# First attention of a four-layer network: reshape of q and k by DMA in a stage of its own, then 64 heads in one stream with transposed scores

## The diff under test

The stage `attn_b` becomes two.

`qkv_b` (class `Qkv0`, built like `Qkv1`) projects q and k with features on partitions, 12 matmuls of 512 columns for each of 16 groups (8 batches x q, k); DVE multiplies by cosine and sine (`turn`), POOL adds and subtracts and later makes the rest `lo`, ACT rounds (`hi`). SP then stores each group of 1 MB with 8 DMAs to `qk0_d`, and the values of a batch with 4 DMAs to `v0_d`. The DRAM layouts do the reshape. ACT's `hi` of group n waits for the stores of group n - 4, since `out` has four slots. The stage ends when the last store has landed.

`attn_b` then loads each of the 64 heads with five DMAs and runs 256 tiles in one stream without a break at batches. Scores are made twice: once as before, only for DVE's row maximum, and once transposed (`scores_turned`), with two more rows in the contraction that hold minus the maximum (rounded and rest) against ones. exp then needs no bias and already has keys on partitions, so the four transposes of each tile are gone. The row sum comes from a column of ones beside the values. The rest `lo` of the probabilities is made on POOL. Per head there are four transposes of the maxima (`turn_shift`), a DVE copy of two rows (`read_shift`) and two short POOL instructions (`shift`).

```diff
-        class Attn0:
...
+        class Qkv0:
...
+            out = R.take(4, H0, 4, SEQ // H0)
...
+        qk0_d = nc.dram_tensor("qk0_d", (NBATCH, 2, H0, 4, D0 // 2, 8, HT0), F32).ap()
+        v0_d = nc.dram_tensor("v0_d", (NBATCH, H0, 2, HT0, QT0, 2 * D0), F32).ap()
...
+        def qkv0_sync(sp, S):
...
+            for n in range(NG2):
+                b, kind = divmod(n, 2)
+                sp.wait_ge(S["lo"], n + 1)
+                for c in range(8):
+                    rows = slice(c * D0 // 2, (c + 1) * D0 // 2)
+                    sp.dma_start(qk0_d[b, kind, :, :, :, c, :].rearrange("h a i s -> i (h a) s"),
+                                 A.out[rows, n % 4].rearrange("i h a s -> i (h a) s").bitcast(F32)
+                                 ).then_inc(S[f"st{n % 4}"], 16)
+                if kind == 1:
+                    sp.wait_ge(S["v_lo"], 2 * (b + 1))
+                    for odd in range(2):
+                        for c2 in range(2):
+                            rows = slice(odd * HT0, (odd + 1) * HT0)
+                            sp.dma_start(v0_d[b, odd::2, c2].rearrange("t s j d -> s t (j d)"),
...
+        def qkv0_gpsimd(pool, S):
...
+            for n in range(NG2 + 1):
+                at = n % 3
+                if n % 2 == 1 and n // 2 + 2 < NBATCH:
+                    pool.wait_ge(S["xn"], n // 2 + 2)
+                    ln_gpsimd(pool, S, n // 2 + 2)
+                if n < NG2:
+                    pool.wait_ge(S["by_sin"], n + 1)
+                    nc.gpsimd.tensor_tensor(A.by_cos[:, at, 0], A.by_cos[:, at, 0], A.by_sin[:, at, 1], ALU.subtract
+                                            ).then_inc(S["sum"], 1)
+                    nc.gpsimd.tensor_tensor(A.by_cos[:, at, 1], A.by_cos[:, at, 1], A.by_sin[:, at, 0], ALU.add
+                                            ).then_inc(S["sum"], 1)
+                if n:
...
+                    nc.gpsimd.tensor_tensor(A.out[:, slot, :, 2:4], full, A.out[:, slot, :, 0:2].bitcast(F32),
+                                            ALU.subtract).then_inc(S["lo"], 1)
...
+            def hi(n):
+                at, slot = n % 3, n % 4
+                act.wait_ge(S[f"st{slot}"], 128 * (n // 4))
+                act.wait_ge(S["sum"], 2 * (n + 1))
...
+        class Attn0:
...
+            NQ, NV, NP, NPT = 6, 7, 4, 5
...
+        LS0, LA0 = 8, 13
...
+        def attn0_gpsimd(pool, S):
...
+            def shift(n):
+                pool.wait_ge(S["s_read"], S_ITEM[QT0 * n + QT0 - 1] + 1)
...
+                nc.gpsimd.tensor_copy(to[:, :, A.NM].bitcast(F32R), m).then_inc(S["shift_hi"], 1)
+                pool.wait_ge(S["shift_hi"], n + 1)
+                nc.gpsimd.tensor_tensor(to[:, :, A.NM + 1], m, to[:, :, A.NM], ALU.subtract).then_inc(S["shift"], 1)
+
+            for g in range(NG0 + LS0 + 3):
+                e = g - LS0 - 3
+                n, i = divmod(g, QT0)
+                if i == 0 and 1 <= n <= NH0:
+                    shift(n - 1)
+                if 0 <= e < NG0:
+                    pool.wait_ge(S["pT_hi"], e + 1)
+                    pool.wait_ge(S["av"], max(e - A.NPT + 1, 0))
+                    nc.gpsimd.tensor_tensor(A.pT_lo[:, e % A.NPT], A.prob[:, e % A.NP],
+                                            A.pT_hi[:, e % A.NPT].bitcast(F32), ALU.subtract).then_inc(S["pT_lo"], 1)
...
+                    act.wait_ge(S["pT_lo"], max(e - A.NP + 1, 0))
+                    nc.scalar.activation(A.prob[:, e % A.NP], A.sT_ps[:, e % 2], ACT.Exp).then_inc(S["prob"], 1)
...
+            for g in range(NG0 + TAIL0):
+                if g < NG0:
+                    scores(g)
+                n, i = divmod(g, QT0)
+                if i == 2 and 1 <= n <= NH0:
+                    turn_shift(n - 1)
+                if 0 <= g - LS0 < NG0:
+                    scores_turned(g - LS0)
+                if 0 <= g - LA0 < NG0:
+                    values(g - LA0)
+                n, i = divmod(g - LA0 - 3, QT0)
+                if i == QT0 - 1 and 0 <= n < NH0:
+                    turn_o(n)
...
-        for name, stage in (("ffn_a", routed), ("attn_b", attn0), ("ffn_c", routed_again), ("ffn_d", fp4),
+        for name, stage in (("ffn_a", routed), ("qkv_b", qkv0), ("attn_b", attn0), ("ffn_c", routed_again), ("ffn_d", fp4),
```

More of the change, by code:

```diff
@@ new lines, in qkv0_tensor, with transpose_x, group, values @@
+        def qkv0_tensor(pe, S):
+            A = Qkv0
+            def transpose_x(b):
+                pe.wait_ge(S["xn"], b + 1)
+                pe.wait_ge(S["xT_lo"], KD * b)
+                for k in range(KD):
+                    for t in range(TT):
+                        last = nc.tensor.transpose(A.xT_ps[:, k, t * P:(t + 1) * P],
+                                                   A.xn[:, b % 2, t, k * P:(k + 1) * P], ident[:, :])
+                last.then_inc(S["xT_ps"], 1)
+            def group(n):
+                b, kind = divmod(n, 2)
+                if n >= 2:
+                    pe.wait_ge(S["by_sin"], n - 1)
+                if kind == 0:
+                    pe.wait_ge(S["xT_lo"], KD * (b + 1))
+                for part in range(2):
+                    cols = slice(kind * D + part * P, kind * D + (part + 1) * P)
+                    for k in range(KD):
+                        last = matmul3(A.ab_ps[:, n % 2, part], A.w_hi[:, k, cols], A.w_lo[:, k, cols],
+                                       A.xT_hi[:, b % 2, k, :], A.xT_lo[:, b % 2, k, :], k == 0, k == KD - 1)
+                last.then_inc(S["ab_ps"], 1)
+            def values(b):
+                pe.wait_ge(S["v_lo"], 2 * b)
+                for t in range(TT):
+                    cols = slice(t * P, (t + 1) * P)
+                    for k in range(KD):
+                        out_, first, last = A.v_ps[:, t, :], k == 0 and t % 2 == 0, k == KD - 1
+                        hi, lo = A.xT_hi[:, b % 2, k, cols], A.xT_lo[:, b % 2, k, cols]
+                        w_hi, w_lo = A.w_hi[:, k, 2 * D:], A.w_lo[:, k, 2 * D:]
+                        nc.tensor.matmul(out_, hi, w_hi, start=first, stop=False, skip_group_check=True)
+                        nc.tensor.matmul(out_, hi, w_lo, start=False, stop=False, skip_group_check=True)
+                        done = nc.tensor.matmul(out_, lo, w_hi, start=False, stop=last, skip_group_check=True)
+                done.then_inc(S["v_ps"], 1)
@@ L1033, in attn0_tensor @@
                     for t in range(2):
[L1034 removed]
+                        last = nc.tensor.transpose(psum[:, 2 + i, k * D + t * P:k * D + (t + 1) * P],
                                                    A.raw[:, i, t, k * P:(k + 1) * P], ident[:, :])
                 last.then_inc(S["w_ps"], 1)
[L1037 to L1043 removed]
@@ L1156, in attn0_tensor @@
-            batch(0, True, False)
-            with pe.Fori(1, NBATCH - 1) as b:
-                batch(b, False, False)
-            batch(NBATCH - 1, False, True)
-            for part in range(4):
-                mix(NBATCH - 1, part)
+            transpose_x(0)
+            pe.wait_ge(S["sel"], 4)
+            for j in range(2):
+                for e in range(2):
+                    last = nc.tensor.transpose(A.wo_ps[:, j * D + e * P:j * D + (e + 1) * P], A.wo_sel[:, e, j],
+                                               ident[:, :])
@@ new lines, in qkv0_tensor @@
+            last.then_inc(S["w_ps"], 1)
+            pe.wait_ge(S["w_lo"], 4)
+            for b in range(NBATCH):
+                group(2 * b)
+                if b + 1 < NBATCH:
+                    transpose_x(b + 1)
+                group(2 * b + 1)
+                values(b)
+        class Attn0:
+            R = Layout(rounded, 0, R_ELEMS)
+            F = Layout(plain, 0, F_ELEMS)
+            NQ, NV, NP, NPT = 6, 7, 4, 5
+            NM = 96
+            wo_hi, wo_lo = R.take(2, D), R.take(2, D)
+            q, k = R.take(NQ, SEQ), R.take(NQ, SEQ)
+            v = R.take(NV, QT0, 2 * D0 + 2)
+            pT_hi, pT_lo = R.take(NPT, SEQ), R.take(NPT, SEQ)
+            on_hi, on_lo = R.take(QT0, D), R.take(QT0, D)
+            prob = F.take(NP, SEQ)
+            o_sb = F.take(2, SEQ)
+            o_all = F.take(2, QT0, D)
+            neg_max = F.take(3, QT0)
+            shift = F.take(2, QT0, NM + 2)
+            row_sum, r_sum = F.take(2, QT0, H0), F.take(2, QT0, H0)
+            s_ps, sT_ps, o_ps = psum[:, 0:2, :], psum[:, 2:4, :], psum[:, 4:6, :]
+            oT_ps = psum[:, 6, 0:QT0 * (2 * D0 + 1)].rearrange("p (j n) -> p j n", j=QT0)
+            mix_ps = psum[:, 7, :].rearrange("p (a d) -> p a d", d=D)
+            SEMS = ("ones zero s_ps s_read shift_hi shift sT_ps prob pT_hi pT_lo av o_sb oT_ps o_sum o_red r_sum on on_hi"
+                    " on_lo mix_ps x_new " + " ".join(f"q{i} k{i}" for i in range(NQ)) + " "
+                    + " ".join(f"v{i}" for i in range(NV)))
```

707 lines of the change are left out of this document (347 added, 360 removed).

## The program it belongs to

```python
# x: 8 batches x 512 tokens x 256 features
x = x + 0.5 * L0_ffn(layernorm(x))      # routed feed-forward
x = x + L0_attn(layernorm(x))           # <- the stage that changes
x = x + 0.5 * L0_ffn(layernorm(x))
x = x + 0.5 * L1_ffn(layernorm(x))      # fp4
x = x + L1_attn(layernorm(x))
x = x + 0.5 * L1_ffn(layernorm(x))

def L0_attn(emb):                       # H = 8 heads, D = 32
    q, k, v = (einsum('bse,pe->bsp', emb, W).reshape(B, H, S, D) for W in (W1, W2, W3))
    q, k = rope(q), rope(k)             # pairs of neighbouring features are turned
    attn = softmax(einsum('bhqd,bhkd->bhqk', q, k) / sqrt(H))
    out = swapaxes(einsum('bhqk,bhkd->bhqd', attn, v), 1, 2).reshape(B, S, P)
    return row_linear(out, Wo)          # mixes along tokens
```

## The kernel as it stood

| | us |
|---|---|
| median of 3 runs | 3364.64 (3363.68 to 3366.46) |
| the profiled execution | 3367.27 |
| its span, first to last instruction | 3365.4 |
| stage `attn_b` in it, 449.72 to 1187.58 | 737.9 |

### One profiled run, no edit

The page is one execution under the profiler, slowest core; times in us unless marked ns, Lnnn a source line. Parts: engine busy times, 40 slices in busy tenths (PEclk is TensorE's granted clock), DMA queues, the critical chain, the costliest instruction groups (busy, mean ns, idle before and its releaser), DMA issues. The chain is left out here.

```text
span 3365.4 us, 52378 instructions
## 1 busy us (share of the span) xinstructions
PE 2963.8 (88%) x17852; PEld 2498.1 (74%) x17852; DVE 2330.3 (69%) x4313; ACT 1957.9 (58%) x4126; POOL 1288.6 (38%) x1231
## 2 busy tenths in 40 slices
PE   7999978888888789999389967599999999996997
PEld 6898866666666578898388856477777777775886
DVE  6533457777777764334788768688888888886885
ACT  4444437666667634444355433278888888884553
POOL 3201332222222032014132347666676766763321
PEclk9999978999999989999699979899999999998998
DMA  5457310000000023453200046732222222211001
GB/s 176 162 212 277 133 37 1 1 0 0 0 0 0 1 85 141 176 213 118 78 0 0 1 160 240 264 98 74 67 68 75 68 68 70 73 36 52 0 0 51
DMA packets 120416, 275.58 MB, mean 82 GB/s; under 512 B 20119, under 2 KB 55959, under 8 KB 113303
## 3 DMA queue, kind: packets, MB, share of 16 engines
q1 hardware_dynamic: 108694, 177.74, 16.3%
q0 software_dynamic: 11520, 95.24, 7.6%
HBM read 182.35 MB, written 90.58 MB: 81 GB/s over the span
## 5 line engine op out<-in xcount | busy, mean ns | idle before, releaser
L143 PE MATMUL psum<-rounded 128*128 128x512 f32 (+3 forms) x1856 | 668.3, 360 | 114.7 <-DVE x L1505 32.6
L144 PE MATMUL psum<-rounded 128*128 128x512 f32 (+3 forms) x1856 | 649.4, 350 | 0.0
L145 PE MATMUL psum<-rounded 128*128 128x512 f32 (+3 forms) x1856 | 648.6, 349 | 0.0
L2039 POOL TENSOR_TENSOR plain<-plain 128x512 f32<-128x512 f32 x512 | 517.2, 1042 | 248.4 <-DVE plain L2092 248.4
L143 PEld LDWEIGHTS psum<-rounded 128*128 128x128 f32 (+1 forms) x1856 | 367.2, 198 | 163.4 <-issue 86.8
L557 DVE TENSOR_TENSOR rounded<-plain,rounded 128x512 fp32r<-128x512 f32 x272 | 187.8, 691 | 382.3 <-ACT rounded L374 375.3
L2055 ACT ACTIVATE plain<-psum,plain 128x512 f32<-128x512 f32 x512 | 354.3, 692 | 164.5 <-DVE plain L2082 164.1
L2082 DVE TENSOR_REDUCE plain<-psum 128x1 f32<-128x512 f32 x512 | 351.6, 687 | 133.8 <-PE psum L2133 121.6
L145 PEld LDWEIGHTS psum<-rounded 128*128 128x128 f32 (+1 forms) x1856 | 366.2, 197 | 34.8
L144 PEld LDWEIGHTS psum<-rounded 128*128 128x128 f32 (+1 forms) x1856 | 367.6, 198 | 23.9
L2086 DVE TENSOR_TENSOR rounded<-psum,rounded 128x512 fp32r<-128x512 f32 x512 | 347.7, 679 | 6.5 <-ACT rounded L2061 5.7
(11 more groups left out here) (205 smaller groups left out, 6468.6 us busy)
## 6 DMA issues: line engine op xcount, KB each, us to landing
qk_d<-rounded SPq DMA_DIRECT2D x40, 1024.0 KB, 5.2
rounded<-qk_d SPq DMA_DIRECT2D x512, 64.0 KB, 2.0
rounded<-qk_d SPq DMA_DIRECT2D x128, 128.0 KB, 2.6
y_sorted<-plain SPq DMA_DIRECT2D x19, 512.0 KB, 3.7
plain<-x_sorted SPq DMA_DIRECT2D x18, 512.0 KB, 11.4
v_d<-rounded SPq DMA_DIRECT2D x8, 1024.0 KB, 4.0
rounded<-v_d SPq DMA_DIRECT2D x32, 256.0 KB, 3.4
plain<-in_L_ffn_w_dram SPq DMA_DIRECT2D x4, 1024.0 KB, 6.8
```

Source lines behind the costliest of these rows:

```text
L143: nc.tensor.matmul(out_, w_hi, v_hi, start=start, stop=False)
L144: nc.tensor.matmul(out_, w_hi, v_lo, start=False, stop=False)
L145: return nc.tensor.matmul(out_, w_lo, v_hi, start=False, stop=stop)
L2039: nc.gpsimd.tensor_tensor(pr, pr, A.r_sum[:, at:at + 1].to_broadcast([P, SEQ]), ALU.mult).then_inc(S["norm"], 1)
```

## On the chip

Faster: a run takes 4.4% less time than it did.

The changed kernel takes 3215.23 us (median of 4 runs, 3212.12 to 3217.17) against 3364.58 before, a ratio of 0.9555 with a 95% interval of 0.9538 to 0.9571. That is 149 us less, where 111 were forecast. The profiled execution took 3215.76 us with a span of 3213.9.

A forecast was written before the change was run, and what follows sets the result against it. The old loop was held by hand-overs, PE nearest to a bound; POOL would become attention's longest engine and stores pace `qkv_b`. 737.9 - 215 - 412 = 110.9 us less gives 3254 us, range 3135 to 3330.

The forecast's parts named there:

- The tile, 1.48 us predicted: Attention loop of `attn_b`: each of 256 tiles takes 1.48 us, ends 1.36 and 1.67; stage 412 us.
- GpSimd's 1.40: Attention tile in `attn_b`: POOL's work sums to 1.40 us, making it the longest engine, the others within 0.1 us.
- the 6% given to hand-overs: Attention tile in `attn_b`: waits between nearly level engines add 6% to 1.40 us, giving 1.48 us.
- Rival B: In `attn_b` the tile stays at 1.67 us, the stage takes 461 us, total 3302; chance 0.22.
- `qkv_b`, 215 us predicted: New projection stage: 32 us to the first store, 8 batches of 22.5 us, 3 us for last landing and barrier.
- the 9.0 taken: Stores of q and k in `qkv_b`: 9.0 us a group at 116 GB/s, between 7.3 and 10.7 us.
- What decides is the number of partitions: Stores in `qkv_b`: fewer partitions make each packet longer, so 16-partition stores reach 116 GB/s.
- ACT's `hi` will wait for free slots: In `qkv_b` stores take 22.5 us a batch, twice POOL's pace, so ACT's rounding waits for them.
- Rival A: In `qkv_b` stores hide at 4.1 us a group and POOL paces: stage 121 us, total 3160; chance 0.22.
- SyncE, eight issues of 0.43 = 3.4 us a group: In `qkv_b` SP's issuing of a group's eight stores takes 3.4 us, below POOL's 5.05 us a group.
- Rival C: Slower than before: 256-byte stores in `qkv_b` cost about twice the forecast, 18 us a group, total 3398; chance 0.06.
- the even point: Store cost in `qkv_b` at which the total equals the old kernel's: 15.9 us a group, 62 ns a packet.

The follow-up runs named there:

- e2_perm: The changed kernel with q and k rows reordered, so one store of 128 partitions replaces eight of 16 per group: 3198.7 us, ratio 0.9509.

## Review

### Why the prediction was right and wrong

**What goes.** The reshape's chain and the transposes left the tile, as predicted; the two stages hold all of the gain.

**The tile, 1.48 us predicted.** Measured 1.418: 255 steps between the first score at 644.0 and the last at 1005.5. GpSimd is the fullest engine, over the 90% asked for, at clock 1.00. TensorE's 92 to 94% is above the 85 to 90 given, VectorE's 84 to 85% at the lower edge. The mis-sized term is GpSimd's 1.40: subtractions follow each other every 1.26 us, not 1.29, and `shift` costs 0.37 us a head, 0.09 a tile, not 0.12, so 5.40 / 4 = 1.35. On that come 5%, near the 6% given to hand-overs, but mostly for another reason: 14 holds by VectorE of 0.95 us make 0.05 us a tile of the 0.07. That the two numbers are near each other is luck. Rest of the stage: 396.8 - 256 x 1.418 = 33.8 us, 33 predicted. Rival B (1.67) did not come.

**`qkv_b`, 215 us predicted.** The first store came 30.7 us after the first load (32 predicted). Stores took 7.6 us a group, not the 9.0 taken and just inside the ends 7.3 to 10.7, the values 3.8, not 4.5: 19.1 us a batch for 22.5, and 8 x 3.4 = 27 us is more than the whole miss of the stage, 24 us. What failed is the step "What decides is the number of partitions [...]. Fewer partitions make each packet longer.": it took the stores one at a time, but each lands 3.5 us after its issue and the next follows after 0.95, so that three or four of different partitions run at once. With long runs such stores moved 212 GB/s. What the prediction cites from the Trainium skill ("SBUF — State Buffer", "Door 1: The DMA port swizzle": 16 partitions, 104 GB/s, 10.1 us a group by it) does not fit these rows either, 7.6 us a group.

**"ACT's `hi` will wait for free slots".** It did not: the waits ended with the sums. I costed the engines by GpSimd's busy time, 10.1 us a batch, and did not follow the chain through the layer norm, 18.8 us on average. The stores were the limit by a hair only, 19.1 against 18.8, so the sign of the step (the stores outlast GpSimd) held by luck, while its picture (engines waiting for slots, DMA near full at 116 GB/s) did not: 159 to 169 GB/s at 0.82 to 0.84. Rival A rested on the same error: with faster stores alone the stage came to 176 us, not 121.

**SyncE, eight issues of 0.43 = 3.4 us a group.** Issues took 0.9 us each, back to back; with long runs 0.53 (median). The stage's first store, with nothing under way in the queue, took 0.33 us to issue, so the length of an issue seems to follow what the queue still holds; a row of a load did not show that.

**Rival C** fell: 256-byte stores took 25 ns a packet here and 23 at a share of 95% (e2_perm), each with the values' longer ones among them, where the even point was 62.

### What to carry to other kernels

Before a stage is costed by its fullest engine or its queue, follow one turn of its loop through the timeline: here a chain of latencies took 19 us where the fullest engine was busy for 11, and where it is as long as the queue, an experiment must remove both to show what either hides (4, 15 and 41 us here). A step in an engine's order that the next batch does not need, like the layer norm ahead of `xT_hi`, belongs behind what it does need. VectorE's work on SBUF alone was not free beside a full GpSimd, however small the instruction; leave such work on the engine where it waits for nobody, and ask for a result no earlier than it is made.

### What the runs showed of the hardware

- VectorE and GpSimd held each other up on SBUF: 128x4 instructions of 0.19 us took 1.19 (GpSimd behind VectorE's subtraction; 0.65 behind its copy), and of 0.16 us took 0.9 to 1.2 (VectorE behind GpSimd).
- Runs of 256 B into DRAM cost little here against long ones, the values' stores among both: 219 GB/s at a share of 95% from 128 partitions, 230 at 91% with runs of 8 KB from 16 partitions. The two together in one queue gave 159 GB/s at 82%.
- TensorE's granted clock in `qkv_b` was 0.84 on average in 520 to 600 us: after 7 us of idle the matmuls of 512 columns came 0.43 us apart (516.3 to 521.4, clock 0.50, the 1.2 GHz level), from 522.8 on in the same burst 0.23 to 0.24 (clock 1.00, 2.4 GHz).
